# Slot tables of three of the first eight batches built on GpSimd in place of VectorE, at the seam between a cross-attention and an expert layer

## The chip, the cores and the metric

One core of one Trainium2 chip. The metric is the device time of the one launch in microseconds (us), the median of three runs. Five engines work side by side, each through its own instructions in order: PE (TensorE), DVE (VectorE), ACT (ScalarE), POOL (GpSimd) and SP, which issues transfers. They meet only at semaphores.

## The reference, cut to what matters

Six layers follow one another over 64 batches of 128 tokens with 128 channels: attention, cross-attention and a feed-forward layer, then all three kinds again. The change lies where the fifth (the second cross-attention) hands over to the sixth (a mixture of eight experts). The end of the fifth layer:

```python
x = _ln(x + ca, ln2_g, ln2_b)
ff = jax.nn.relu(x @ lin1_w.T + lin1_b) @ lin2_w.T + lin2_b
return _ln(x + ff, ln3_g, ln3_b)
```

The sixth layer first sorts tokens to experts. Each token goes to its two best experts; each expert takes at most 38 tokens of a batch, and a token's place is its position among those that chose the expert:

```python
top_k_logits, expert_indices = jax.lax.top_k(logits, K)          # K = 2
pos = jnp.cumsum(one_hot, axis=0) * one_hot - 1
...
buf = jnp.zeros((E, expert_capacity, Cc), x.dtype)               # 8 experts, 38 places
xr = jnp.repeat(x, K, axis=0)
expert_inputs = buf.at[ei.ravel(), pos.ravel()].add(xr)
```

## The kernel before, in words

**Tiling.** All of x lies in SBUF for the whole run. The cross-attention (`l1_cross`) works on quads, that is, four batches at a time, 16 of them, as a software pipeline: one segment handles the middle of quad c, the beginning of quad h, the end of quad p, and the input of quad l. Every engine has its own hand-written `segment` with the order of its work. The order of the last two segments differs, since h and then c are missing there, and the free places are filled with the first work of the next stage, through the table `after`: "c and not h" is the last segment but one (c = quad 15, p = quad 14), "not c" the last (p = quad 15).

**End of a quad.** PE computes the second linear layer in two halves (`feed`, L2661). DVE adds it to the residual (`third_sum`, L3066), takes the statistics (L3071), POOL turns them into reciprocal roots (`roots(p, 3)`, L2959), DVE normalises (`normalise_third`, L3075, four instructions of 128x128), POOL multiplies by the gain (`gain`, L2992), DVE adds the product to x (`residual`, L3115). POOL also forms the next residual in a product and a sum (`second_residual`, L2980, needed by the next quad's `third_sum`). `gain` comes before `second_residual` in POOL's order.

**Slot tables.** The expert layer (`moe`) takes eight batches per iteration. A batch n needs a 128x304 table `m_disp`: one row per token, a one where one of its two keys equals the column number (304 = 8 experts by 38 places). `slots` (L3543) builds it on DVE in two instructions:

```python
dve.tensor_scalar(d, core.slot, key[:, 0, n:n + 1], None, ALU.is_equal).then_inc(sem["c1"], BATCH)
dve.wait_ge(sem["c1"], i + BATCH * (n + 1))
dve.scalar_tensor_tensor(out=d, in0=core.slot, scalar=key[:, 1, n:n + 1], in1=d, op0=ALU.is_equal,
                         op1=ALU.add).then_inc(sem["disp"], BATCH)
```

The table has two buffers, so `slots(n)` waits until PE has used table n - 2. PE multiplies batch n by its table (`dispatch`, L3289, a matmul of 304 columns that shows as two records), ACT copies the product to `m_xt` (`slots_copy`, L3403). The experts of the first iteration wait for all eight copies (`pe.wait_ge(sem["xt"], i + STEP)`), and start with L3303 and L3306. PE's order in the last segment is: turn quad 15, `dispatch(0)`, `dispatch(1)`, the first linear layer, `dispatch(2)`, `dispatch(3)`, first half of `feed`, `dispatch(4)`, second half of `feed`, `dispatch(5)`, `(6)`, `(7)`.

**DVE's order** in the last segment but one, from the keys on: slots 0 and 1, `third_sum` and statistics of quad 14, slots 2, `normalise_third(14)`, slots 3, `residual(14)`; in the last: slots 4, `third_sum` and statistics of quad 15, slots 5 and 6, `normalise_third(15)`, slots 7, `residual(15)`.

**POOL's order** in the same two segments: `roots(15, 2)`, `add_bias(15)`, `roots(14, 3)`, `gain(14)`, `second_residual(15)`; then `roots(15, 3)`, `gain(15)`, and, once `residual(15)` is done, two memsets of the new stage. The engines enter the new stage only after `residual(15)`.

Later iterations of the expert layer build their tables inside the loop; they are not touched.

Of the kernel before, what the change touches and what calls it, by code (L numbers as in the profile page):

```python
# [6 lines left out]
ALU = mybir.AluOpType  # L7
# [10 lines left out]
P = 128  # L18
# [4 lines left out]
STEP = 32  # L23
UNIT = STEP // STREAMS
BATCH = STEP // PER_ITER
# [2488 lines left out]
def l1_cross(core, psum, before, inp):  # L2514
# [443 lines left out]
    def gpsimd(pool):  # L2958
# [43 lines left out]
        def run(after):  # L3002
            stage.enter(pool)

            def segment(c, h, p, l):
                if l:
                    roots(l, 0)
                if h:
                    first_residual(h, p)
                if c:  # L3010
                    roots(c, 2)
                    add_bias(c)
                if h:
                    weights(h, 0)
                if l:
                    roots(l, 1)
                if p:
                    roots(p, 3)
                if h:
                    weights(h, 1)  # L3020
                if p:
                    gain(p)
                if p and h and not l:
                    pool.wait_ge(core.opened, 6)
                    after["roots"](0)
                    after["roots"](1)
                if c:
                    second_residual(c)

            first = Quad(1, 0)  # L3030
            roots(first, 0)
            roots(first, 1)
            pool.memset(v[1][:], 0.0).then_inc(sem["blank"], 1)
            segments(pool, N_QUADS, segment)
# [3 lines left out]
    def vector(dve):  # L3038
# [82 lines left out]
        def run(after):  # L3121
            stage.enter(dve)

            def segment(c, h, p, l):
                if l:
                    input_statistics(l)
                if h:
                    maximum(h, 0)
                    subtract(h, 0, c)
                if c and not h:  # L3130
                    after["choose"]()
                if c:
                    second_sum(c)
                    second_statistics(c)
                if c and not h:
                    after["keys"]()
                    after["slots"](0)
                    after["slots"](1)
                elif not c and not h:
                    after["slots"](4)  # L3140
                if h:
                    denominators(h, 0)
                    maximum(h, 1)
                    reciprocals(h, 0)
                if p:
                    third_sum(p)
                if h:
                    subtract(h, 1, c)
                if l:
                    first_statistics(l)  # L3150
                if p:
                    third_statistics(p)
                if h:
                    denominators(h, 1)
                    reciprocals(h, 1)
                if l:
                    values_copy(l, c)
                elif c and not h:
                    after["slots"](2)
                elif not c:  # L3160
                    after["slots"](5)
                    after["slots"](6)
                if p:
                    normalise_third(p, 0)
                    normalise_third(p, 1)
                    if h and not l:
                        dve.wait_ge(core.opened, 6)
                        after["statistics"](0)
                        after["statistics"](1)
                    elif c and not h:  # L3170
                        after["slots"](3)
                    elif not c:
                        after["slots"](7)
                    residual(p)
                    if h and not l:
                        after["normalise"](0)
                        after["normalise"](1)
# [18 lines left out]
def moe(core, psum, before, inp, out, early, late):  # L3196
# [12 lines left out]
    SLOTS = E * K  # L3209
# [3 lines left out]
    N = PER_ITER  # L3213
    stage = Stage(core, "m", 6, before)
    sem = sems(stage, "xn xnT_ps xnT logit_ps logit top idx oh diff eexp prob count_ps used pos key "
                          "disp xt_ps xt h_ps h g_ps z act o_ps oT comb ct_ps ct or_ps orow y_ps x_out c1 c2", "stored padded")
    core.place(early)
    ln = LayerNorm(stage, "mln")
    chain = Chain(stage, "chain", STEP)
# [15 lines left out]
    back = core.sb("m_back", [P, 2, N])  # L3235
    disp = core.sb("m_disp", [P, 2, SLOTS])
    xt = core.sb("m_xt", [P, E, N, K])
    assert nc.sbuf_base <= late
    core.place(late)
    comb = core.sb("m_comb", [P, 2, SLOTS + PAD])  # L3240
    comb2 = core.sb("m_comb2", [P, SLOTS])
# [19 lines left out]
    def tensor(pe):  # L3261
# [27 lines left out]
        def dispatch(i, n, bank=2):  # L3289

            pe.wait_ge(sem["disp"], i + BATCH * (n + 1))

            pe.wait_ge(sem["h"] if n < 2 else sem["xt"], i + (0 if n < 2 else BATCH * (n - 1)))
            pe.matmul(psum[:, bank + n % 2, 0:SLOTS], xn[:, n, :], disp[:, n % 2, :], start=True,  # L3294
                      stop=True).then_inc(sem["xt_ps"], BATCH)
# [88 lines left out]
        def lead_dispatch(n):  # L3384
            if n == 0:
                pe.wait_ge(sem["used"], 1 + STEP)
            if n == 1:
                before.last(pe, "u2")
            dispatch(1, n, 0)

        return dict(run=run, input=lambda s: turn_input(1, s), router=lambda: router(1, 2), places=lambda: places(1, 0),
                    logits_read=lambda: pe.wait_ge(sem["logit"], 1 + STEP), dispatch=lead_dispatch)
# [81 lines left out]
    def gpsimd(pool):  # L3474
# [6 lines left out]
                for s in range(STREAMS):  # L3481
                    ln.rsqrt(pool, i, s)

        return dict(run=run, roots=lambda s: ln.rsqrt(pool, 1, s))

    def vector(dve):
        link = lambda ins: chain.link(dve, ins)
# [122 lines left out]
        def lead_keys():  # L3610
            finish(1, 0)
            keys(1)

        return dict(run=run, statistics=lambda s: statistics(1, s), normalise=lambda s: normalise(1, s),
                    choose=lead_choose, keys=lead_keys, slots=lambda n: slots(1, n))

    stage.sync, stage.tensor, stage.scalar, stage.gpsimd, stage.vector = sync, tensor, scalar, gpsimd, vector
    return stage
# [96 lines left out]
```

## Time and profile before

| what | value |
|---|---|
| runs, median of 3 | 2246.45 us (2244.29 to 2246.77) |
| the profiled execution | 2241.7 us |
| its span, first to last instruction | 2239.9 us |
| mean granted TensorE clock | 0.888 |
| PE busy | 1815.3 us (81%) |
| DVE busy | 1730.7 us (77%) |
| ACT busy | 1492.5 us (67%) |
| POOL busy | 1210.9 us (54%) |

The span is one execution under the profiler; all start times below count from its first instruction. The profiled execution's own time is 1.8 us longer than its span and 4.75 us below the median. The page's 40 slices show POOL idle from the 31st on, where the expert layer runs; the seam of the two layers lies near 1660 to 1682 us. A busy share is a mean over six layers with different limits and says nothing of the seam.

### The profile page before, as it was taken

What the parts mean: (1) busy time and instruction counts of PE and PEld (TensorE: products, weight loads), DVE (VectorE), ACT (ScalarE), POOL (GpSimd) and SP (SyncE); (2) the same over time, 40 slices, a digit from 0 to 9 for tenths busy, and PEclk for the clock granted to TensorE, in tenths of its full rate; (3) what the DMA queues carried; (4) which work ended last, traced back from release to release, by engine and by line L of the source; (5) the groups of instructions that cost most, each with busy time, mean ns of one, the idle gap of its engine ahead of it and who ended that gap; (6) DMA issues with size and microseconds to landing.
All of it is one profiled execution on the core that took longest, in us unless ns stands there. A gap on an engine that the chain in (4) does not pass through costs nothing. (4 is left out here: it accounts for less than half of the span.)

```text
span 2239.9 us, 50883 instructions
## 1 busy us (share of the span) xinstructions
PE 1815.3 (81%) x16174; PEld 1331.7 (59%) x16174; DVE 1730.7 (77%) x4052; ACT 1492.5 (67%) x2635; POOL 1210.9 (54%) x1169
## 2 busy tenths in 40 slices
PE   3777777799999964454488589999979999999998
PEld 2565556466666641222255467777757777777776
DVE  5899998688888869999778468888876566565653
ACT  2788888677777744555478567777736666666665
POOL 2556666588888847888677358888840000000000
PEclk8799998899999975555599789999989999999999
DMA  6000000011111012000000000000000000000000
GB/s 170 2 1 0 0 0 1 10 35 23 23 34 23 16 36 78 0 0 0 1 1 0 12 9 7 8 6 6 1 1 1 10 9 9 0 9 9 9 9 10
DMA packets 63113, 32.44 MB, mean 14 GB/s; under 512 B 27736, under 2 KB 59568, under 8 KB 63024
## 3 DMA queue, kind: packets, MB, share of 16 engines
q1 hardware_dynamic: 60576, 30.42, 5.1%
q10 hardware_dynamic: 2448, 0.90, 0.3%
q8 instruction: 47, 0.77, 0.1%
q14 instruction: 42, 0.34, 0.0%
HBM read 27.12 MB, written 4.19 MB: 14 GB/s over the span
## 5 line engine op out<-in xcount | busy, mean ns | idle before, releaser
L3574 DVE SCALAR_TENSOR_TENSOR m_z<-psum,bias_col,m_hb 128x304 f32<-128x304 f32 x256 | 135.1, 532 | 146.3 <-ACT m_hb L3413 130.1
L3413 ACT ACTIVATE m_hb<-psum,bias_col 128x304 f32<-128x304 f32 x256 | 131.2, 512 | 142.0 <-PE psum L3303 139.0
L224 POOL TENSOR_SCALAR mln_ve<-mln_mv 128x4 f32<-128x4 f32 x16 | 3.8, 238 | 410.3 <-DVE mln_mv L202 410.3
L3306 PE MATMUL psum<-m_xt,w_gate 128*128 128x304 f32 x512 | 175.3, 424 | 6.6 <-DVE m_z L3574 6.3
L3303 PE MATMUL psum<-m_xt,w_fc 128*128 128x304 f32 x512 | 175.6, 425 | 0.6 <-ACT m_xt L3405 0.6
L1541 POOL TENSOR_TENSOR x_gated<-x_score,x_gate 128x1232 f32<-128x1232 f32 x64 | 168.8, 2637 | 11.3 <-ACT x_score L1461 6.9
L1468 ACT COPY x_pT<-psum 77x512 f32<-77x512 f32 x256 | 136.0, 581 | 52.2 <-PE psum L1324 50.7
L3315 PE MATMUL psum<-m_hid,w_proj 128*128 128x304 f32 x512 | 170.2, 419 | 0.0
L523 POOL TENSOR_SCALAR_AFFINE_SELECT a_prob<-a_prob 128x1024 f32<-128x1024 f32 x128 | 137.7, 1098 | 47.8 <-ACT a_prob L579 47.0
L573 ACT ACTIVATE a_prob<-psum 128x1024 f32<-128x1024 f32 x128 | 129.9, 1029 | 45.3 <-PE psum L701 27.3
L1548 POOL TENSOR_TENSOR x_gated<-x_gated,x_rden 128x1232 f32<-128x1232 f32 x62 | 139.3, 2247 | 32.3 <-DVE x_rden L1645 27.6
L1324 PE MATMUL psum<-const,x_gated 128*77 128x128 f32 x1024 | 140.4, 281 | 14.7 <-DVE x_gated L1651 9.1
L1324 PEld LDWEIGHTS psum<-const,x_gated 128*77 128x77 f32 x1024 | 117.1, 150 | 50.3 <-issue 20.9
L579 ACT ACTIVATE a_prob<-a_prob 128x1024 f32<-128x1024 f32 x128 | 134.8, 1069 | 0.1
L3306 PEld LDWEIGHTS psum<-m_xt,w_gate 128*128 128x128 f32 x512 | 96.7, 191 | 45.8 <-DVE m_z L3574 13.4
L3420 ACT ACTIVATE m_hid<-m_z 128x304 f32<-128x304 f32 x256 | 114.8, 448 | 8.9 <-DVE m_z L3574 8.5
L3315 PEld LDWEIGHTS psum<-m_hid,w_proj 128*128 128x128 f32 x512 | 96.7, 190 | 32.6
L1799 PE MATMUL psum<-wq,f_xqT 128*128 128x512 bf16 x64 | 37.6, 587 | 88.3 <-DVE f_h L2074 61.8
L3303 PEld LDWEIGHTS psum<-m_xt,w_fc 128*128 128x128 f32 x512 | 90.9, 192 | 23.4 <-ACT m_xt L3405 1.4
L1627 DVE TENSOR_REDUCE x_mx<-psum 128x16 f32<-128x1232 f32 x64 | 91.7, 1432 | 15.6 <-PE psum L1312 15.0
L1639 DVE TENSOR_REDUCE x_den<-x_score 128x16 f32<-128x1232 f32 x64 | 91.3, 1427 | 15.6 <-ACT x_score L1461 15.6
L1633 DVE TENSOR_TENSOR x_score<-psum,x_mx 128x1232 f32<-128x1232 f32 x64 | 92.1, 1438 | 5.0 <-DVE x_mx L1627 1.2
(408 smaller groups left out, 5586.0 us busy)
## 6 DMA issues: line engine op xcount, KB each, us to landing
x_ctx<-in_ctx_dram SPq DMA_DIRECT2D x32, 154.0 KB
x_mask<-in_mask_BxSxS_ik_dram SPq DMA_DIRECT2D x64, 77.0 KB, 2.7
x_resident<-in_x_dram SPq DMA_DIRECT2D x8, 512.0 KB, 7.3
out_dram<-x_resident SPq DMA_DIRECT2D x8, 512.0 KB, 3.2
x_gate<-in_fside_BxSxS_dram SPq DMA_DIRECT2D x16, 154.0 KB, 2.5
w_fc<-in_L_ffn_w_c_fc_dram SPq DMA_DIRECT2D x1, 2048.0 KB, 10.1
w_gate<-in_L_ffn_w_gate_dram SPq DMA_DIRECT2D x1, 2048.0 KB, 15.1
const<-in_const_dram SPq DMA_DIRECT2D x1, 607.0 KB, 6.4
```

Of the source, the lines that this page charges most:

```text
L523: pool.affine_select(out=v, in_=v, compare_op=ALU.is_ge, fill=0.0, base=0, pattern=[[0, 8], [1, P]], channel_multiplier=-1).then_inc(sem[" ...
L573: act.activation(prob[:, m % RING, :], psum[:, b0:b0 + 2, :].rearrange("p g t -> p (g t)"), ACT.Tanh, scale=S_SCALE).then_inc(sem["tanh"], UH)
L579: act.activation(v, v, ACT.Exp, scale=CAP).then_inc(sem["p"], UH)
L1324: ins = pe.transpose(psum[0:NCTX, TURN + j % 2, g * P:(g + 1) * P], gated[:, n % 2, at:at + NCTX], core.ident)
L1468: act.copy(pT[0:NCTX, n % 2, j, :], psum[0:NCTX, TURN + j % 2, :]).then_inc(sem["pT"], 1)
L1541: pool.tensor_tensor(heads(gated[:, n % 2, :]), heads(score[:, n, :]), bc(gate[q.s][:, n, :], 1, H), ALU.mult).then_inc(sem["gated"], UB)
L1548: pool.tensor_tensor(g, g, bc(rden[:, n % 2, :], 2, NCTX), ALU.mult).then_inc(sem["weighted"], UB)
L3303: pe.matmul(psum[:, 2 + k % 2, 0:N * K], core.w_fc[:, e, f * P:(f + 1) * P], rhs, start=True, stop=True).then_inc(sem["h_ps"], PER_STEP)
L3306: pe.matmul(psum[:, 4 + k % 2, 0:N * K], core.w_gate[:, e, f * P:(f + 1) * P], rhs, start=True, stop=True).then_inc(sem["g_ps"], PER_STEP)
L3315: ins = pe.matmul(psum[:, 6 + e % 2, 0:N * K], core.w_proj[:, e, f, :], hid[:, k % 4, :], start=(f == 0), stop=(f == NF - 1))
L3413: act.activation(hb[:, k % 2, :], psum[:, 2 + k % 2, 0:N * K], ACT.Identity, bias=bias[:, fcb + k:fcb + k + 1]).then_inc(sem["h"], PER_STEP)
L3574: dve.scalar_tensor_tensor(out=z[:, k % 2, :], in0=psum[:, 4 + k % 2, 0:N * K], scalar=bias[:, gb + k:gb + k + 1], in1=hb[:, k % 2, :], op ...
```

## The change

Tables 3, 5 and 7 of the first iteration are built on POOL, in three instructions (two compares into two tiles, one addition), with a new tile `m_disp2` (128x304) and two new semaphores, `pool_c` and `pool_disp`. DVE builds tables 0, 1, 2, 4 and 6 as before. On POOL, table 3 stands ahead of `gain(14)`, table 5 behind `second_residual(15)`, table 7 behind `gain(15)`. PE waits for `pool_disp` before the three dispatches. No transfer is added or removed.

```diff
--- before.py
+++ after.py
@@ -3018,14 +3018,20 @@
                     roots(p, 3)
                 if h:
                     weights(h, 1)
+                if p and c and not h:
+                    after["slots"](3)
                 if p:
                     gain(p)
+                if p and not c:
+                    after["slots"](7)
                 if p and h and not l:
                     pool.wait_ge(core.opened, 6)
                     after["roots"](0)
                     after["roots"](1)
                 if c:
                     second_residual(c)
+                if c and not h:
+                    after["slots"](5)
 
             first = Quad(1, 0)
             roots(first, 0)
@@ -3158,7 +3164,6 @@
                 elif c and not h:
                     after["slots"](2)
                 elif not c:
-                    after["slots"](5)
                     after["slots"](6)
                 if p:
                     normalise_third(p, 0)
@@ -3167,10 +3172,6 @@
                         dve.wait_ge(core.opened, 6)
                         after["statistics"](0)
                         after["statistics"](1)
-                    elif c and not h:
-                        after["slots"](3)
-                    elif not c:
-                        after["slots"](7)
                     residual(p)
                     if h and not l:
                         after["normalise"](0)
@@ -3213,7 +3214,7 @@
     N = PER_ITER
     stage = Stage(core, "m", 6, before)
     sem = sems(stage, "xn xnT_ps xnT logit_ps logit top idx oh diff eexp prob count_ps used pos key "
-                          "disp xt_ps xt h_ps h g_ps z act o_ps oT comb ct_ps ct or_ps orow y_ps x_out c1 c2", "stored padded")
+                          "disp xt_ps xt h_ps h g_ps z act o_ps oT comb ct_ps ct or_ps orow y_ps x_out c1 c2", "stored padded pool_c pool_disp")
     core.place(early)
     ln = LayerNorm(stage, "mln")
     chain = Chain(stage, "chain", STEP)
@@ -3235,7 +3236,9 @@
     back = core.sb("m_back", [P, 2, N])
     disp = core.sb("m_disp", [P, 2, SLOTS])
     xt = core.sb("m_xt", [P, E, N, K])
+    disp2 = core.sb("m_disp2", [P, SLOTS])
     assert nc.sbuf_base <= late
+    BY_VECTOR, BY_POOL = (0, 1, 2, 4, 6), (3, 5, 7)
     core.place(late)
     comb = core.sb("m_comb", [P, 2, SLOTS + PAD])
     comb2 = core.sb("m_comb2", [P, SLOTS])
@@ -3289,7 +3292,9 @@
         def dispatch(i, n, bank=2):
 
             pe.wait_ge(sem["disp"], i + BATCH * (n + 1))
-
+            products(i, n, bank)
+
+        def products(i, n, bank):
             pe.wait_ge(sem["h"] if n < 2 else sem["xt"], i + (0 if n < 2 else BATCH * (n - 1)))
             pe.matmul(psum[:, bank + n % 2, 0:SLOTS], xn[:, n, :], disp[:, n % 2, :], start=True,
                       stop=True).then_inc(sem["xt_ps"], BATCH)
@@ -3386,7 +3391,11 @@
                 pe.wait_ge(sem["used"], 1 + STEP)
             if n == 1:
                 before.last(pe, "u2")
-            dispatch(1, n, 0)
+            if n in BY_POOL:
+                pe.wait_ge(sem["pool_disp"], BY_POOL.index(n) + 1)
+            else:
+                pe.wait_ge(sem["disp"], 1 + BATCH * (BY_VECTOR.index(n) + 1))
+            products(1, n, 0)
 
         return dict(run=run, input=lambda s: turn_input(1, s), router=lambda: router(1, 2), places=lambda: places(1, 0),
                     logits_read=lambda: pe.wait_ge(sem["logit"], 1 + STEP), dispatch=lead_dispatch)
@@ -3481,7 +3490,18 @@
                 for s in range(STREAMS):
                     ln.rsqrt(pool, i, s)
 
-        return dict(run=run, roots=lambda s: ln.rsqrt(pool, 1, s))
+        def lead_slots(n):
+            k = BY_POOL.index(n)
+            d = disp[:, n % 2, :]
+            pool.wait_ge(chain.sem, STEP)
+            pool.wait_ge(sem["xt_ps"], 1 + BATCH * (n - 1))
+            pool.tensor_scalar(d, core.slot, key[:, 0, n:n + 1], None, ALU.is_equal).then_inc(sem["pool_c"], 1)
+            pool.tensor_scalar(disp2[:], core.slot, key[:, 1, n:n + 1], None, ALU.is_equal).then_inc(sem["pool_c"], 1)
+            pool.wait_ge(sem["pool_c"], 2 * (k + 1))
+            pool.tensor_tensor(d, d, disp2[:], ALU.add).then_inc(sem["pool_disp"], 1)
+            pool.wait_ge(sem["pool_disp"], k + 1)
+
+        return dict(run=run, slots=lead_slots, roots=lambda s: ln.rsqrt(pool, 1, s))
 
     def vector(dve):
         link = lambda ins: chain.link(dve, ins)
@@ -3611,8 +3631,19 @@
             finish(1, 0)
             keys(1)
 
+        def lead_slots(n):
+            k = BY_VECTOR.index(n)
+            units = BATCH if n != BY_VECTOR[-1] else BATCH * (1 + len(BY_POOL))
+            if n >= 2:
+                dve.wait_ge(sem["xt_ps"], 1 + BATCH * (n - 1))
+            d = disp[:, n % 2, :]
+            dve.tensor_scalar(d, core.slot, key[:, 0, n:n + 1], None, ALU.is_equal).then_inc(sem["c1"], units)
+            dve.wait_ge(sem["c1"], 1 + BATCH * (k + 1))
+            dve.scalar_tensor_tensor(out=d, in0=core.slot, scalar=key[:, 1, n:n + 1], in1=d, op0=ALU.is_equal,
+                                     op1=ALU.add).then_inc(sem["disp"], units)
+
         return dict(run=run, statistics=lambda s: statistics(1, s), normalise=lambda s: normalise(1, s),
-                    choose=lead_choose, keys=lead_keys, slots=lambda n: slots(1, n))
+                    choose=lead_choose, keys=lead_keys, slots=lead_slots)
 
     stage.sync, stage.tensor, stage.scalar, stage.gpsimd, stage.vector = sync, tensor, scalar, gpsimd, vector
     return stage
```

## Rows read from the trace of the kernel before

**Rows 1.** Windows view; from:to, length, busy (count) of PE, PEld, DVE, ACT, POOL, then clock.

```profile
1660.00:1682.00 22.00, 14.33 (x62) 8.69 (x61) 16.21 (x43) 6.46 (x13) 8.70 (x10) 0.88 0.00 1
1682.00:1690.00 8.00, 7.94 (x24) 5.64 (x25) 4.51 (x19) 5.71 (x11) 0.00 (x0) 0.70 0.00 0
```

**Rows 2.** Chain that ended last, 1660 to 1690; start, duration, work.

```profile
1678.70 1.36 DVE m_disp L3550
...
1680.15 1.36 PE psum L3294 x2
...
1681.59 0.42 ACT m_xt L3405
...
1682.06 1.38 PE psum L3303 x2
```

**Rows 3.** Timeline of DVE, 1660 to 1682; start, duration, work, idle before in brackets.

```profile
1664.14 1.12 DVE L3080 TENSOR_SCALAR x_z<-x_u,x_mv,x_rstd 128x128 f32<-128x128 f32 x4 [0.93 <-POOL x_rstd L2966]
...
1665.65 1.35 DVE L3550 SCALAR_TENSOR_TENSOR m_disp<-const,m_key,m_disp 128x304 f32<-128x304 f32 x1
1666.93 1.75 DVE L3119 TENSOR_TENSOR x_resident<-x_resident,x_w 128x512 f32<-128x512 f32 x1
1668.60 1.38 DVE L3548 TENSOR_SCALAR m_disp<-const,m_key 128x304 f32<-128x304 f32 x1
1670.09 0.54 DVE L3550 SCALAR_TENSOR_TENSOR m_disp<-const,m_key,m_disp 128x304 f32<-128x304 f32 x1
1673.35 0.69 DVE L3069 TENSOR_TENSOR x_u<-psum,x_plus 128x512 f32<-128x512 f32 x1 [2.73 <-PE psum L2666]
...
1677.20 1.11 DVE L3080 TENSOR_SCALAR x_z<-x_u,x_mv,x_rstd 128x128 f32<-128x128 f32 x4
...
1679.97 0.68 DVE L3119 TENSOR_TENSOR x_resident<-x_resident,x_w 128x512 f32<-128x512 f32 x1
```

**Rows 4.** Timeline of POOL, 1660 to 1682.

```profile
1662.88 1.23 POOL L2966 TENSOR_TENSOR x_rstd<-x_ve,minus_half 128x4 f32<-128x4 f32 x1 [0.17 <-POOL x_ve L2961]
1665.39 1.27 POOL L2995 TENSOR_TENSOR x_w<-x_z,b_ln_g 128x512 f32<-128x512 f32 x1 [1.29 <-issue]
1666.63 1.50 POOL L2983 TENSOR_TENSOR x_plus<-x_z,b_ln_g 128x512 f32<-128x512 f32 x1
1668.28 1.53 POOL L2985 TENSOR_TENSOR x_plus<-x_plus,b_x_plus 128x512 f32<-128x512 f32 x1
...
1675.93 1.24 POOL L2966 TENSOR_TENSOR x_rstd<-x_ve,minus_half 128x4 f32<-128x4 f32 x1 [0.17 <-POOL x_ve L2961]
1678.45 1.27 POOL L2995 TENSOR_TENSOR x_w<-x_z,b_ln_g 128x512 f32<-128x512 f32 x1 [1.28 <-issue]
```

**Rows 5.** Timeline of PE, 1670 to 1682.

```profile
1670.72 0.75 PE L3294 MATMUL psum<-m_disp,m_xn 128*128 128x304 f32 x2 [1.09 <-issue]
1671.31 1.95 PE L2666 MATMUL psum<-wT,x_hT 128*128 128x128 f32 x16
1676.37 2.28 PE L3294 MATMUL psum<-m_disp,m_xn 128*128 128x304 f32 x4 [3.11 <-issue]
```

**Rows 6.** Tile m_disp, 1656 to 1682; count: shortest/median/longest ns, first and last start.

```profile
L3548 DVE TENSOR_SCALAR m_disp<-const,m_key x8: 343/372/1483, 1657.2 to 1678.2; 128x304 f32<-128x304 f32 x8
L3550 DVE SCALAR_TENSOR_TENSOR m_disp<-const,m_key,m_disp x8: 533/535/1352, 1658.8 to 1678.7; 128x304 f32<-128x304 f32 x8
```

**Rows 7.** POOL groups by shape; count | busy us, mean ns | idle before.

```profile
L523 POOL TENSOR_SCALAR_AFFINE_SELECT a_prob<-a_prob 128x1024 f32<-128x1024 f32 x128 | 137.7, 1098 | 47.8 <-ACT a_prob L579 47.0
...
L2995 POOL TENSOR_TENSOR x_w<-x_z,b_ln_g 128x512 f32<-128x512 f32 x16 | 20.3, 1267 | 16.1 <-issue 16.1
...
L1989 POOL TENSOR_SCALAR f_xqn<-f_xqn 128x512 bf16<-128x512 bf16 x16 | 10.8, 678 | 14.2 <-DVE f_xqn L2122 13.2
...
L2399 POOL TENSOR_SCALAR_AFFINE_SELECT a_wt<-a_wt 128x512 f32<-128x512 f32 x16 | 10.2, 634 | 27.4 <-DVE a_wt L2466 27.4
...
L1029 POOL TENSOR_TENSOR su_bo_rest<-su_bo_rest,su_bo_part 128x128 f32<-128x128 f32 x2 | 0.9, 426 | 0.2
```

## The prediction, on record before the changed kernel ran

> **What bounds the seam now.** I read the kernel from the outside in. First the windows view, for the length of the stretch that the change can reach: 22.0 us from 1660 to 1682, PE busy 14.3 us of it and POOL 8.7 [rows 1]. Seen by itself POOL has much room there, and the expert layer behind it is not touched. No engine is full; what counts is which wait ends last.
>
> Next the chain that ended last, read from its end: the experts' first matmul starts at 1682.06, right behind ACT's copy of batch 7 (1681.59), that behind the matmul on table 7 (1680.15), that behind DVE's second instruction for table 7 (1678.70, 1.36 us) [rows 2]. So table 7 ends the seam.
>
> Then DVE and POOL side by side, because the durations of equal instructions differ. An m_disp instruction takes 0.34 or 0.53 us at its shortest and up to 1.48 and 1.35 at its longest [rows 6]. The long ones are those under which POOL works: table 3's second instruction starts at 1665.65 and ends at 1667.00, 0.34 us after `gain(14)` ends at 1666.66; `residual(14)` ends 0.55 us after POOL's next product; table 4's compare ends 0.17 us after POOL's sum (1669.81 to 1669.98) [rows 3, 4]. POOL's product in between took 1.50 where `gain`, of the same form and size, took 1.27. The two engines do not run such instructions together; they take turns. That is the fact on which everything below rests: work moved to POOL does not lie beside this DVE work, it lies in front of it or behind it.
>
> Last, PE for what waits on what: `dispatch(4)` starts at 1670.72 when table 4 is done (1670.63), the second half of `feed` follows it, and `third_sum(15)` waits for that until 1673.35 [rows 3, 5]. So table 4 is on the path, and before it `residual(14)` and `gain(14)`.
>
> **Price of a table on POOL.** The trace of before has no compare with a column of keys there. The nearest rows are the selects in f32, which also decide per element: 634 ns at 512 columns, 1098 at 1024, so 0.906 ns a column and 0.446 us at 304; and the clip at 512 columns of 16 bits, 0.678 us [rows 7]. I take 0.50, close to the select, whose type is the same, and keep 0.446 and 0.678 as ends. The sum has two full inputs: 426 ns at 128 columns, 1267 at 512, so 0.426 + 176 x 0.00219 = 0.81 us, with 0.43 and 1.27 as outer ends [rows 7]. Between an instruction and one that waits for it POOL needs 0.15 us (1668.13 to 1668.28) [rows 4]. A table is 2 x 0.50 + 0.15 + 0.81 = 1.96 us, from 1.47 to 2.78. DVE paid 0.37 + 0.54, unblocked [rows 6].
>
> The selects show no great price for deciding per element. The Trainium skill (GPSIMD Engine Reference, section 3.1 Elementwise) gives about 12 cycles an element where the GpSimd code branches on data; an estimate from it is 304 x 12 / 1.2 GHz = 3.0 us per compare, and the sum below would then be some +16 us. I go by the selects.
>
> **Step A, table 3 ahead of `gain(14)`.** POOL's roots end at 1664.11 and DVE's four normalisations start at 1664.14 [rows 3, 4]. Table 3's first compare, whose keys and buffer are free by then, starts in the same moment. Both engines now take turns: 1.81 us of POOL instructions and 1.12 of DVE. One after the other they end at 1667.0. Since a DVE instruction that has waited needs only part of its length afterwards (0.34 of 0.54), some 2.5 us is the other end; I take 2.7, so 1666.8, and `gain(14)` 0.13 later, at 1666.9 in place of 1665.39: +1.5. Table 3 itself is done about when it was before (1667.00), so PE gains nothing there. Taken back: POOL's product no longer waits for table 3 on DVE, 1.50 becomes 1.27, -0.23. Given again: table 5's first compare now stands right behind `second_residual`, in front of DVE's second instruction for table 4, which ends after 0.50 + 0.34 in place of the 0.65 from 1669.98 to 1670.63, +0.2. Table 4, `dispatch(4)`, `feed`, `third_sum(15)` and the statistics come 1.5 us later.
>
> **Step B, table 5 off DVE.** `normalise_third(15)` starts at 1677.20, and the roots that it needs end at 1677.17 [rows 3, 4]. Tables 5 and 6 on DVE were hidden under the roots, so taking one away gains 0. On POOL, `roots(15, 3)` now stands behind table 5, which ends near 1674, while the statistics come near 1676.9: hidden, with about 3 us to spare. The next residual, later by 1.5 us, is ready near 1671.3, well before `third_sum(15)`.
>
> **Step C, table 7 behind `gain(15)`.** Before, table 7 was built while `gain` ran: from the end of the normalisation (1678.31) to the end of the table (1680.06) 1.75 us [rows 2, 3]. After: 0.14 to `gain`, 1.27 for it [rows 4], 1.96 for the table, and `residual(15)` takes its turn between the compares, 0.55 less the 0.15 that POOL waits anyway, so 0.4. Together 3.77, that is +2.0. The matmul (1.36), the copy (0.42) and the start of the experts follow unchanged. `residual(15)` and the entry into the next stage come later too, but before the copy. No transfer moves; the waits on PE name another semaphore and cost nothing by themselves.
>
> **Sum.** 1.5 + 0 + 2.0 = +3.5 us. On the profiled execution that is 2241.7 + 3.5 = 2245.2; it ran 4.75 us below the median of the runs, so for the median 2246.45 + 3.5 = 2250.0. What a measurement of this kernel can tell from no change is about 0.2%, 4.5 us; +3.5 is 0.16%, inside it, on the slower side.
>
> **Rivals.**
>
> *The compare is dear.* Its excess over 0.50 counts five times: two compares in A, one in front of table 4, two in C. The total passes +4.5 from 0.70 us per compare. At 1.0 us it is 3.5 + 2.5 = +6.0, 2252.5, slower. For it: no row shows a compare against a key per partition on POOL. Against it: the clip of 512 columns needs 0.678 [rows 7]. Chance 0.24.
>
> *The turns cost less.* With 0.446 per compare and 0.58 for the sum (half way down to the 128-column row) a table is 1.62 us, 0.34 less in A and C each; the turns in A end at the 2.5 us, -0.2; the compare in front of table 4, and `residual(15)` in C, slip into pauses, -0.2 and -0.4. 3.5 - 0.68 - 0.8 = +2.0, 2248.4. For it: the row of the select. Against it: all three blocked rows of DVE ended only behind POOL. Chance 0.20.
>
> *PE keeps its clock.* The granted clock is 0.70 from 1682 to 1690, 0.88 before [rows 1], and a pair of 304-column matmuls takes 0.75 us at 1670.72, 1.36 at 1680.15 [rows 2, 5]: the lower level, 1.2 GHz, came after PE's idle time of 3.11 us. After the change `dispatch(5)` can follow `feed` at once. Were the full clock kept, the last pair would save 0.6 and the 8 us up to 1690 0.30 x 8 = 2.4: +0.5, 2246.95. Against it: PE's pause before `dispatch(7)` grows by the 2 us of step C, so it loses the clock there. Chance 0.04.
>
> **How the numbers follow.** The forecast has 0.49, of which 0.04 lie above +4.5; something that no row shows and that makes it faster by over 0.2%, 0.03. Nothing in the seam could pay back so much: the forecast would have to be wrong by 8 us in 22. Faster 0.03; same 0.45 + 0.20 + 0.04 = 0.69; slower 0.24 + 0.04 = 0.28. Range: the low end is the cheap case, +2.0, less the 2.2 us that the lowest of the three runs lies under their median, 2246.2. The high end is the dear compare, +6.0, and 0.5 for runs and stricter turns, 2253.0. That leaves out less than 2 in 10.
>
> **What would show it.** In the changed profile: three new groups on POOL near 0.5, 0.5 and 0.8 us; `normalise_third(14)` stretched from 1.12 to over 2 us; `gain(14)` starting near 1666.9; table 4 done near 1672.1; `third_sum(15)` near 1674.9; `normalise_third(15)` still starting with the end of the roots; table 7 done near 1683.6 and the first expert matmul near 1685.6. It is wrong if POOL's compares run beside DVE's normalisations, if `gain(14)` starts before 1666, or if the expert layer behind takes up the delay.

## The result, and the profile after

The changed kernel takes 2253.74 us, median of 8 runs (2250.32 to 2255.07), against 2246.67 for the kernel before, also 8 runs (2242.23 to 2249.3). The ratio is 1.0032, 95% interval 1.0021 to 1.0043: slower by 7.1 us, by 4.7 to 9.7. The forecast was 2250.0, range 2246.2 to 2253.0: right about the side, too small by half. The forecast lay inside what a measurement can tell from no change; the change came out slower beyond that, an outcome to which the prediction gave a chance of 0.28.

The profiled execution after the change has a span of 2252.1 us, 12.2 more than the one before. That is not all the change's. The seam can be measured by itself, from PE's count of places (its first matmul on m_oh, ahead of every changed instruction) to the experts' first matmul; I call this stretch the ruler. Before, it starts here and ends with the row at 1682.06 of [rows 2]: 28.64 us. The timeline of PE before (start, duration, work, idle time before it):

```profile
1653.42 0.23 PE L3284 MATMUL psum<-m_oh,until 128*128 128x64 bf16 x1 [2.13 <-DVE m_oh L3516]
```

And PE after the change:

```profile
1660.46 0.23 PE L3287 MATMUL psum<-m_oh,until 128*128 128x64 bf16 x1 [1.21 <-DVE m_oh L3536]
...
1679.52 0.75 PE L3299 MATMUL psum<-m_disp,m_xn 128*128 128x304 f32 x2 [2.64 <-issue]
1680.11 3.04 PE L2666 MATMUL psum<-wT,x_hT 128*128 128x128 f32 x16
...
1692.67 1.35 PE L3299 MATMUL psum<-m_disp,m_xn 128*128 128x304 f32 x2 [5.65 <-issue]
1694.58 1.38 PE L3308 MATMUL psum<-m_xt,w_fc 128*128 128x304 f32 x2 [0.56 <-ACT m_xt L3414]
```

The ruler after is 1694.58 - 1660.46 = 34.12 us, +5.48. The profiled execution was already 7.0 us late when the seam began (1660.46 against 1653.42), with the same instructions up to there; over all the profiled executions in this document this start wanders between 1653.42 and 1662.81, while from the experts' first matmul to the last instruction they take 557.5 to 557.9 us (556.3 in the last kernel below). So the ruler tells what the change does to the seam. It repeats to 0.1 us where `feed(15)` keeps its clock (28.58 to 28.65 below). Where the clock falls there, as shown further down, the scatter is larger: two more executions of the changed seam, in kernels whose only addition is spare work on POOL far behind it, gave 34.35 and 34.02. The totals tell what a user sees, with intervals of 4 to 6.5 us.

POOL after the change, to be read against [rows 4]:

```profile
1671.08 1.13 POOL L3498 TENSOR_SCALAR m_disp<-const,m_key 128x304 f32<-128x304 f32 x1
1672.20 1.14 POOL L3499 TENSOR_SCALAR m_disp<-const,m_key 128x304 f32<-128x304 f32 x1
1673.43 0.82 POOL L3501 TENSOR_TENSOR m_disp<-m_disp 128x304 f32<-128x304 f32 x1
1674.38 1.27 POOL L2995 TENSOR_TENSOR x_w<-x_z,b_ln_g 128x512 f32<-128x512 f32 x1
1675.61 1.27 POOL L2983 TENSOR_TENSOR x_plus<-x_z,b_ln_g 128x512 f32<-128x512 f32 x1
...
1678.53 1.10 POOL L3498 TENSOR_SCALAR m_disp<-const,m_key 128x304 f32<-128x304 f32 x1
...
1688.34 1.26 POOL L2995 TENSOR_TENSOR x_w<-x_z,b_ln_g 128x512 f32<-128x512 f32 x1 [1.28 <-issue]
1689.58 1.06 POOL L3498 TENSOR_SCALAR m_disp<-const,m_key 128x304 f32<-128x304 f32 x1
1690.62 1.04 POOL L3499 TENSOR_SCALAR m_disp<-const,m_key 128x304 f32<-128x304 f32 x1
1691.74 0.82 POOL L3501 TENSOR_TENSOR m_disp<-m_disp 128x304 f32<-128x304 f32 x1
```

A compare takes 1.04 to 1.14 us, not 0.50, the sum 0.82, as worked out. A table is 3.0 to 3.2 us instead of 1.96. `gain(14)` starts 3.27 us after the start of `normalise_third(14)`; before it was 1.25.

DVE after the change, to be read against [rows 3]:

```profile
1671.11 1.32 DVE L3086 TENSOR_SCALAR x_z<-x_u,x_mv,x_rstd 128x128 f32<-128x128 f32 x4 [0.93 <-POOL x_rstd L2966]
1675.74 1.68 DVE L3125 TENSOR_TENSOR x_resident<-x_resident,x_w 128x512 f32<-128x512 f32 x1 [3.31 <-issue]
...
1678.82 0.60 DVE L3642 SCALAR_TENSOR_TENSOR m_disp<-const,m_key,m_disp 128x304 f32<-128x304 f32 x1
1683.24 0.69 DVE L3075 TENSOR_TENSOR x_u<-psum,x_plus 128x512 f32<-128x512 f32 x1 [3.82 <-PE psum L2666]
...
1687.09 1.11 DVE L3086 TENSOR_SCALAR x_z<-x_u,x_mv,x_rstd 128x128 f32<-128x128 f32 x4 [0.93 <-POOL x_rstd L2966]
1689.69 0.94 DVE L3125 TENSOR_TENSOR x_resident<-x_resident,x_w 128x512 f32<-128x512 f32 x1 [1.48 <-issue]
```

`normalise_third(14)` runs beside two compares in 1.32 us, 0.20 longer than before: the compares do not shut it out. Table 4's second instruction takes 0.60 beside a compare, against 0.54, and `residual(15)` 0.94 against 0.68. The sums and products still do shut out: `residual(14)` takes 1.68 under the product at 1675.61. `third_sum(15)` comes 12.13 us after the start of `normalise_third(14)`, against 9.21 before. From there to `normalise_third(15)` it is 3.85 us in both.

The windows view after the change, with the columns of [rows 1]; the sixth number behind the length, after the five busy times, is the granted clock:

```profile
1677.00:1679.40 2.40, 0.00 (x0) 0.00 (x0) 2.30 (x3) 0.00 (x0) 2.38 (x2) 1.00 0.00 0
1680.10:1683.10 3.00, 3.00 (x18) 2.99 (x17) 0.00 (x0) 0.41 (x1) 1.37 (x2) 0.61 0.00 0
...
1692.70:1697.70 5.00, 4.44 (x8) 2.62 (x9) 0.61 (x2) 2.37 (x4) 0.23 (x2) 0.50 0.00 2
1698.20:1704.00 5.80, 5.43 (x24) 3.77 (x23) 4.99 (x25) 4.41 (x9) 1.24 (x2) 1.00 0.00 0
```

PE waits 2.64 us for table 4 with the full clock (1.00) still granted, and in the second half of `feed(15)` behind it the clock is 0.61 on average, so that it falls to the lower level, 1.2 GHz, on the way: 3.04 us instead of 1.95. At the experts' start it is 0.50, and full again from 1698.2; the pairs there take 1.35 and 1.38 us, as before the change (1.36 and 1.38 [rows 2]).

### The profile page after: what moved, and what is told of

The parts are those of the page before. It is cut to its first block and busy times, and to the rows that moved or that the text cites. A ratio compares the mean times of both kernels' runs of the same rounds, so it can differ in the third digit from the quotient of the medians.

```text
span 2252.1 us, 50876 instructions
## 1 busy us (share of the span) xinstructions
PE 1808.2 (80%) x16165; PEld 1329.6 (59%) x16174; DVE 1729.3 (77%) x4046; ACT 1492.2 (66%) x2635; POOL 1218.8 (54%) x1178
```

## The experiments

All are compared by the ruler (one profiled execution each) and by the ratio of totals to the kernel before.

| kernel | ruler, us | against before | ratio of totals, 95% interval |
|---|---|---|---|
| before | 28.64 | | |
| changed | 34.12 | +5.48 | 1.0032 (1.0021 to 1.0043) |
| changed, spare instructions behind POOL's last work (two kernels) | 34.35, 34.02 | +5.71, +5.38 | one run each |
| no table on POOL | 28.58 | -0.06 | 1.0010 (1.0001 to 1.0020) |
| table 5 only | 28.65 | +0.01 | 0.9992 (0.9983 to 1.0001) |
| table 7 only | 31.23 | +2.59 | 1.0009 (0.9999 to 1.0018) |
| table 3 only | 32.03 | +3.39 | 1.0016 (1.0005 to 1.0027) |
| one compare per table | 30.94 | +2.30 | 1.0000 (0.9989 to 1.0012) |
| five spare matmuls | 34.45 | +5.81 | 1.0022 (1.0007 to 1.0036) |
| two spare matmuls | 33.06 | +4.42 | 1.0017 (1.0007 to 1.0027) |
| two operations per compare | 36.41 | +7.77 | 1.0040 (1.0026 to 1.0054) |
| earlier tables on DVE | 26.13 | -2.51 | 0.9996 (0.9986 to 1.0006) |
| earlier tables, spare matmuls | 26.17 | -2.47 | 0.9986 (0.9976 to 0.9996) |

### One table at a time

The four kernels keep the new tile, the two semaphores and the split waits of PE, and differ in who builds which table; the calls on DVE stand at their old places. The edit, cut, here for table 5:

```diff
+                    elif c and not h:
+                        after["slots"](3)
+                    elif not c:
+                        after["slots"](7)
                     residual(p)
...
-    BY_VECTOR, BY_POOL = (0, 1, 2, 4, 6), (3, 5, 7)
+    BY_VECTOR, BY_POOL = (0, 1, 2, 3, 4, 6, 7), (5,)
...
+            if n not in BY_POOL:
+                return
             k = BY_POOL.index(n)
```

No table on POOL. 

> The ruler for all of these: the time from PE's first matmul on m_oh (the counting of places, ahead of every changed instruction) to the experts' first matmul; before 28.64 us, after 34.12, +5.48. Here all eight tables are on VectorE again, at their old places, but the new tile, the two new semaphores and the split waits of PE stay. Theory 'seam' (the loss is made by the three tables on POOL, between those two points): ruler 28.6 within 0.3, total against the kernel before 0 within 2 us. Rival 'layout' (part of the loss comes from what else changed in the program, since the profiled execution after the change was already 7 us late when the seam began): ruler 28.6 as well, but total +2 to +5 us.

The ruler is back, 28.58. The total is 0.1% up, at the edge of its interval, where "layout" asked for +2 to +5.

Table 5. 

> Only table 5 on POOL. Theory 'seam': tables 5 and 6 on VectorE were hidden under the roots of quad 15, and POOL's compares hardly hold up VectorE (a normalisation beside them took 1.32 in place of 1.12), so ruler 28.6 to 28.9, total 0 to +0.3. By the prediction on record (engines take turns) +0.2. Rival 'VectorE was the bound': ruler 27.6 to 28.2, since 1 us of VectorE work is gone. 'Layout': total +2 or more with the same ruler.

Ruler 28.65: 1 us of work taken off DVE in the last segment is worth nothing, since the roots end the wait there; and three POOL instructions of 3.0 us, with nothing on the path behind them, cost nothing. Its program has the same tile and semaphores, and its total is not above the kernel before. So "layout" is not borne out: the totals less the ruler's part scatter on both sides of zero (some +2 us for no table on POOL, -2 for table 5).

Table 7. 

> Only table 7 on POOL, behind gain(15). Theory 'seam': from the start of normalise_third(15) to the end of table 7 it was 2.85 us before and 5.47 after, so ruler +2.6, 31.2; total +2.6. Rival 'the residual is what is late' (the next stage is entered after residual(15), not after table 7): ruler +0.9, since the residual moves less. 'Layout': total +5 or more.

The ruler is 31.23, as "seam" had it; it is table 7, not `residual(15)`, that ends the seam.

Table 3. 

> Only table 3 on POOL, ahead of gain(14). Theory 'seam': gain(14) 2.0 us later against normalise_third(14), table 4 1.8 later, and 1.1 more because the second half of feed(15) falls into the lower clock (3.04 in place of 1.95): ruler 31.5, total +2.9. Rival 'the clock has nothing to do with it' (feed half stays 1.95): ruler 30.4, total +1.8. The three single tables then add up to the +5.5 of the ruler, or do not.

The ruler is 32.03, 0.5 above "seam": `gain(14)` starts at 13.98 us on the ruler (before 11.97), table 4 is done at 18.96 (17.21), and the second half of `feed(15)` takes 3.58 us. The three single tables add up to 0.01 + 2.59 + 3.39 = 5.99 against 5.48 together; the difference is about that of the half feed, 3.58 alone (mean granted clock 0.53) and 3.04 with all three (0.61). How long it takes scatters with the clock: in the two further executions of the changed seam it was 3.25 (0.56) and 2.93 (0.63).

### What the compare costs

> The changed kernel, with 24 spare instructions on POOL behind its last work of the run, where POOL is idle: a TENSOR_SCALAR of 128x152 and 128x304 each as a compare with a column of numbers, a compare with a constant, a product with a column, a product with a constant, three times over; their result is used by nothing. In the seam a compare with a column of 304 took 1.04 to 1.13 us where I had taken 0.50. Theory 'the compare is the price': both compares near 1.04 at 304, both products near 0.45. Rival 'the column operand is the price': compare and product with a column near 1.04, both with a constant near 0.45. Rival 'every TENSOR_SCALAR in f32 costs this': all four near 1.04. At 152 columns about 0.6 for the dear ones if the price is by the column, 1.0 if it is by the instruction.

The spare instructions, one of four lines:

```diff
+                    for put in (lambda: pool.tensor_scalar(disp2[:, 0:w], core.slot[:, 0:w], p, None, ALU.is_equal),
```

The groups of POOL by shape (count, busy us, mean ns, idle before); L3495 compares with a column, L3496 with a constant, L3497 multiplies with a column, L3498 with a constant:

```profile
L3495 POOL TENSOR_SCALAR m_disp<-const,minus_half 128x304 f32<-128x304 f32 x3 | 3.3, 1096 | 0.3
...
L3497 POOL TENSOR_SCALAR m_disp<-const,minus_half 128x304 f32<-128x304 f32 x3 | 3.2, 1050 | 0.3
L3496 POOL TENSOR_SCALAR m_disp<-const 128x304 f32<-128x304 f32 x3 | 3.0, 1004 | 0.2
L3498 POOL TENSOR_SCALAR m_disp<-const 128x304 f32<-128x304 f32 x3 | 2.9, 971 | 0.2
...
L3495 POOL TENSOR_SCALAR m_disp<-const,minus_half 128x152 f32<-128x152 f32 x3 | 2.0, 674 | 0.2
...
L3496 POOL TENSOR_SCALAR m_disp<-const 128x152 f32<-128x152 f32 x3 | 1.8, 587 | 0.2
```

The third theory holds: every TENSOR_SCALAR of this kind costs about 1 us at 304 columns, the column operand adds under 0.1, the compare as such next to nothing. From 152 to 304 columns the compare with a column grows by 0.42, that is 2.8 ns a column; the rest, 0.25, is per instruction.

> The changed kernel with seven spare forms of 304 columns behind POOL's last work, three times over, their results used by nothing: the clip (two operations with constants) in f32, the clip in 16 bits, one product in 16 bits, the compare with a column from f32 into 16 bits, the select in f32, a product of two full-size f32 operands of which one is a repeated column, and a sum of two f32 tiles. All four one-operation TENSOR_SCALARs in f32 took 0.97 to 1.10 us at 304 columns. Theory 'type' (TENSOR_SCALAR on POOL is dear in f32 and cheap in 16 bits): clip in f32 1.0 or more, both 16-bit forms 0.50 to 0.55, the compare into 16 bits in between. Rival 'number of operations' (one operation is dear, two with constants cheap): clip 0.5 in both types, product in 16 bits 1.0. In both the select is 0.45 and the sum 0.82; the repeated column 0.7 to 0.8, below the 1.05 of the same product as TENSOR_SCALAR.

```diff
+                for put in (lambda: pool.tensor_scalar(t, core.slot, 6.0, -6.0, ALU.min, ALU.max),
...
+                            lambda: pool.tensor_scalar(half[:], half[:], 6.0, None, ALU.mult),
```

L3497 is the clip in f32, L3498 in 16 bits, L3499 the product in 16 bits, L3500 the compare into 16 bits, L3501 the select, L3503 the repeated column, L3504 the sum:

```profile
L3500 POOL TENSOR_SCALAR m_half<-const,minus_half 128x304 bf16<-128x304 f32 x3 | 3.2, 1079 | 0.3
...
L3499 POOL TENSOR_SCALAR m_half<-m_half 128x304 bf16<-128x304 bf16 x3 | 3.1, 1043 | 0.2
...
L3504 POOL TENSOR_TENSOR m_disp<-const,m_disp 128x304 f32<-128x304 f32 x3 | 2.2, 723 | 0.2
L3503 POOL TENSOR_TENSOR m_disp<-const,minus_half 128x304 f32<-128x304 f32 x3 | 2.1, 695 | 0.2
L3498 POOL TENSOR_SCALAR m_half<-m_half 128x304 bf16<-128x304 bf16 x3 | 1.4, 474 | 0.3
...
L3501 POOL TENSOR_SCALAR_AFFINE_SELECT m_disp<-m_disp 128x304 f32<-128x304 f32 x3 | 1.3, 445 | 0.2
L3497 POOL TENSOR_SCALAR m_disp<-const 128x304 f32<-128x304 f32 x3 | 1.3, 442 | 0.3
```

Not the type: the product costs 1.04 in 16 bits as well, and the clip 0.44 in f32. Both rows that I had leaned on, the clip and the select, belong to cheap forms. A product with a repeated column as a second full operand (0.70) is cheaper than the same product as TENSOR_SCALAR (1.05).

That pointed to the number of operations, so both compares of the changed kernel got a second one (the first is shown):

```diff
-pool.tensor_scalar(d, core.slot, key[:, 0, n:n + 1], None, ALU.is_equal)
+pool.tensor_scalar(d, core.slot, key[:, 0, n:n + 1], 1.0, ALU.is_equal, ALU.mult)
```

> The changed kernel with both compares on POOL given a second operation, a product with 1.0, which changes no value. On POOL a TENSOR_SCALAR of 304 columns with one operation took 0.97 to 1.10 us, in f32 and in 16 bits, with two constants 0.44 (f32) and 0.47 (16 bits). Theory 'number of operations': the compare falls to 0.45 to 0.55, a table from 3.0 to 1.8 us; gain(14) and table 7 each 1.1 to 1.2 earlier than in the changed kernel, and table 4 comes early enough that the second half of feed(15) may or may not keep the clock: ruler 30.6 to 31.9, against 34.12 of the changed kernel and 28.64 of the kernel before; total +2 to +3.3. That is the case that the forecast on record had in mind (+3.5 at 0.50 per compare). Rival 'the column operand or the compare keeps the dear path': 1.05 as before, ruler 34.

A miss for both sides. The same groups of POOL, the first and the second compare of a table:

```profile
L3498 POOL TENSOR_SCALAR m_disp<-const,m_key 128x304 f32<-128x304 f32 x3 | 4.7, 1565 | 0.2
L3499 POOL TENSOR_SCALAR m_disp<-const,m_key 128x304 f32<-128x304 f32 x3 | 3.9, 1298 | 0.0
```

The compare became dearer, 1.30 at its shortest, and the ruler went up to 36.41. So two operations as such are not cheap; a clip by two constants is. This compare kept its column operand, so whether the short form needs minimum and maximum, or two constants, was not separated. As a third length of table the run still serves: a table takes 3.55 to 4.06 us instead of 2.98 to 3.17, table 7 ends 1.2 later against `normalise_third(15)`, and `third_sum(15)` comes 1.1 later on the ruler. Half of that 1.1 is the longer table (`dispatch(4)` starts 0.6 later); the rest is `dispatch(4)` itself, which now ran at the lower clock, 1.35 us in place of 0.75.

### Length or place

> The changed kernel, but on POOL only the first compare of tables 3, 5 and 7 is made; the second compare and the sum are left out, so tokens of these three batches go to their first expert only. Theory 'length' (the loss is the 3.0 us that a table takes on POOL, twice on the path): gain(14) about 0.2 later than before, table 7 0.7 later, the second half of feed(15) back at 1.95; ruler 29.5 to 29.9, total +1.0. Rival 'place' (any POOL instruction ahead of gain(14) and behind gain(15) disturbs the turns of VectorE and POOL): ruler 31 or more.

```diff
-            pool.tensor_scalar(d, core.slot, key[:, 0, n:n + 1], None, ALU.is_equal).then_inc(sem["pool_c"], 1)
-            pool.tensor_scalar(disp2[:], core.slot, key[:, 1, n:n + 1], None, ALU.is_equal).then_inc(sem["pool_c"], 1)
-            pool.wait_ge(sem["pool_c"], 2 * (k + 1))
-            pool.tensor_tensor(d, d, disp2[:], ALU.add).then_inc(sem["pool_disp"], 1)
+            pool.tensor_scalar(d, core.slot, key[:, 0, n:n + 1], None, ALU.is_equal).then_inc(sem["pool_disp"], 1)
```

The ruler is 30.94, between the two. "Length" is right part by part: `gain(14)` 0.26 later than before, table 4 0.06, table 7 0.7 against its normalisation. What it missed is PE:

```profile
1668.38 1.95 PE L2666 MATMUL psum<-wT,x_hT 128*128 128x128 f32 x16
1673.29 0.75 PE L3299 MATMUL psum<-m_disp,m_xn 128*128 128x304 f32 x2 [2.97 <-issue]
1673.88 3.48 PE L2666 MATMUL psum<-wT,x_hT 128*128 128x128 f32 x16
```

The first half of `feed(15)` starts 1.8 us earlier on the ruler than before (12.46 against 14.27), since table 3 is ready sooner; table 4 is not, so PE's pause ahead of `dispatch(4)` grows from the 1.09 of [rows 5] to 2.97, and as in the changed kernel the second half is slow behind it, 3.48 instead of 1.95. The parts add up: 0.06 + 0.7 + 1.53, against +2.30. That the earlier table 3, through the pause, cost these 1.5 us is read from the rows; no run filled the pause of this kernel.

### The clock in the pause

> The changed kernel, with five spare matmuls of 512 columns on PE between the first half of feed(15) and dispatch(4), where PE waits 2.64 us for table 4; their result is used by nothing. Theory 'clock': the second half of feed(15) ran at the lower clock because PE had waited; with the pause filled it takes 1.95 in place of 3.04, third_sum(15) comes 1.1 earlier, ruler 33.0, total +6. Rival 'the clock fell for another reason': feed half stays 3.0, ruler 34.1; or the spare matmuls end behind table 4 and the ruler grows.

```diff
+                        for _ in range(5):
+                            pe.matmul(psum[:, S_BANK + 3, :], core.w["x_l1"][:, 0:P], zT[2][:], start=True, stop=True)
                         after["dispatch"](4)
```

The feed half was back at 1.95, but the ruler was 34.45, not 33.0: five matmuls took 4.5 us, not the 2.3 I had worked out (a matmul of 512 columns shows as two records), so `dispatch(4)` came at 20.56 instead of 19.06 on the ruler. With two:

> The changed kernel with two spare matmuls of 512 columns in the pause of PE ahead of dispatch(4), in place of five. Five took 4.4 us and pushed dispatch(4) back by 1.5, but the second half of feed(15) behind them was back at 1.95 us. Theory 'clock': two take 1.8 us and end before table 4 is done, dispatch(4) stays at 19.06 on the ruler, feed's second half takes 1.95 in place of 3.04, third_sum(15) 1.0 to 1.1 us earlier, ruler 33.0 to 33.1. Rival 'two are too few to keep the clock': feed's second half 2.5 to 3.3 and ruler 33.6 to 34.3.

The ruler is 33.06, as "clock" had it. PE behind the spare matmuls, and the windows view of them and of the feed half:

```profile
1680.25 0.75 PE L3301 MATMUL psum<-m_disp,m_xn 128*128 128x304 f32 x2 [0.93 <-issue]
1680.84 1.95 PE L2666 MATMUL psum<-wT,x_hT 128*128 128x128 f32 x16
...
1677.50:1679.30 1.80, 1.80 (x5) 0.51 (x4) 1.80 (x2) 0.00 (x0) 1.66 (x3) 1.00 0.00 0
1680.80:1682.80 2.00, 2.00 (x18) 1.96 (x17) 0.00 (x0) 0.41 (x1) 1.40 (x2) 1.00 0.00 0
```

With PE at work until 0.93 us before `dispatch(4)` the clock stays at 1.00, the feed half takes 1.95, and 1.06 us of the 5.48 are gone (0.96 and 1.29 against the two further executions of the changed seam). Two matmuls that compute nothing are worth a microsecond. The executions without spare matmuls in that pause fit: the six with a pause of 0.64 to 1.16 us ahead of `dispatch(4)` have the feed half at 1.95, the six with 2.58 to 2.97 at 2.93 to 3.58.

### Earlier tables on DVE

DVE waits for roots and gains in the seam, so the tables can be built there without POOL. From the kernel before, cut:

```diff
                 elif not c and not h:
-                    after["slots"](4)
+                    after["slots"](5)
+                    after["slots"](6)
...
                 elif c and not h:
                     after["slots"](2)
+                    after["slots"](3)
                 elif not c:
-                    after["slots"](5)
-                    after["slots"](6)
+                    after["slots"](7)
...
                     elif c and not h:
-                        after["slots"](3)
-                    elif not c:
-                        after["slots"](7)
+                        after["slots"](4)
                     residual(p)
```

> The kernel before with all tables on VectorE, three of them at earlier places: table 3 in front of normalise_third(14), table 4 between that and residual(14), tables 5 and 6 in front of third_sum(15), table 7 between the statistics of quad 15 and normalise_third(15). Theory 'the tables wait in the wrong places' (VectorE waits for roots and gains, POOL is no help): table 4 is done 2 us earlier, dispatch(4) and feed follow, table 7 is done before gain(15), and the seam ends with residual(15); ruler 25.0 to 25.8, total -3.0 to -3.6, faster than both kernels. Rival 'turns': table 4's two instructions wait for gain(14) and the product behind it, and push residual(14) and the next residual's sum back, so third_sum(15) waits for that: ruler 27.5 to 28.6, total 0 to -1.

The ruler is 26.13, 2.5 us less than before, a little short of the 25.0 to 25.8. DVE's timeline shows why:

```profile
1667.07 1.12 DVE L3080 TENSOR_SCALAR x_z<-x_u,x_mv,x_rstd 128x128 f32<-128x128 f32 x4
1668.37 1.40 DVE L3547 TENSOR_SCALAR m_disp<-const,m_key 128x304 f32<-128x304 f32 x1 [0.18 <-PE psum L3293]
1669.87 1.35 DVE L3549 SCALAR_TENSOR_TENSOR m_disp<-const,m_key,m_disp 128x304 f32<-128x304 f32 x1
1671.15 1.75 DVE L3119 TENSOR_TENSOR x_resident<-x_resident,x_w 128x512 f32<-128x512 f32 x1
...
1674.68 0.68 DVE L3069 TENSOR_TENSOR x_u<-psum,x_plus 128x512 f32<-128x512 f32 x1
...
1681.11 0.69 DVE L3119 TENSOR_TENSOR x_resident<-x_resident,x_w 128x512 f32<-128x512 f32 x1 [1.48 <-issue]
```

Table 4 (1668.37 and 1669.87) takes two turns of 1.4 behind `gain(14)` and the product after it, and so does `residual(14)`; but it no longer stands behind `residual(14)`, and `third_sum(15)` comes 1.67 earlier on the ruler. Table 7 is hidden, and the experts start 0.75 us after `residual(15)`. The total, 0.9996, cannot tell this from no change.

With spare matmuls in the pause that is left:

```diff
                         after["dispatch"](7)
+                        after["spare"](4)
...
+        def spare(times):
+            for _ in range(times):
+                pe.matmul(psum[:, 7, :], xn[:, 0, :], xnT[:, 0:4 * P], start=True, stop=True)
```

> The kernel with the earlier tables on VectorE (ruler 26.13, total 0.9996 of the kernel before), with four spare matmuls of 512 columns on PE behind dispatch(7), in its pause of 4.1 us before the experts. Theory 'clock': the pause lets PE fall to the lower level, so the experts' first pairs take 1.22 to 1.35 us in place of 0.68; with the pause filled they take 0.68 from the start, the ruler stays 26.1, and some 0.6 to 2 us are saved behind it, as far as ACT's two table loads let PE run; total -3 to -4.5 us against the kernel before, 0.998 to 0.9987. Rival 'ACT sets the pace there': pairs at 0.68, but the experts' fourth pair comes no earlier, total as without, -1 to -2.5.

PE, with the spare matmuls, the experts' first and eighth pair and the first pair of the projection, then DVE:

```profile
1679.16 3.60 PE L3393 MATMUL psum<-m_xnT,m_xn 128*128 128x512 f32 x8
1683.47 0.75 PE L3303 MATMUL psum<-m_xt,w_fc 128*128 128x304 f32 x2 [0.72 <-POOL m_oT L3483]
...
1688.25 0.78 PE L3306 MATMUL psum<-m_xt,w_gate 128*128 128x304 f32 x2 [0.96 <-DVE m_z L3578]
1688.87 0.68 PE L3315 MATMUL psum<-m_hid,w_proj 128*128 128x304 f32 x2
...
1687.66 0.97 DVE L3578 SCALAR_TENSOR_TENSOR m_z<-psum,bias_col,m_hb 128x304 f32<-128x304 f32 x2 [0.19 <-DVE m_comb L3566]
```

The experts' pairs run at 0.68 to 0.75 from the start, where the earlier tables alone need 1.35 and the kernel before 1.38 [rows 2]. The projection starts 31.57 us after the count of places; with the earlier tables alone it was 32.56, before 35.16. So 1.0 of the 2 us came through up to there. The rival did not come true: the fourth pair starts 1.5 us earlier than without the spare matmuls. What holds the eighth is not ACT but DVE: it waits 0.96 us for an `m_z`, which DVE starts only at 1687.66, behind its own `m_comb` instructions. From the experts' first matmul to the last instruction this kernel takes 556.3 us, at least 1.2 less than any other here. The total is 0.9986 (0.9976 to 0.9996), some 3 us faster than the kernel before and, by the two ratios, some 10 than the changed one. By itself a total of this size would be weak, since with no table on POOL and the seam unchanged it was 0.1% up; here the ruler and the stretch behind it go the same way.

## Why the prediction was wrong

**Price of a table: the term that failed.** "I take 0.50, close to the select": it is 1.04 to 1.14. The sum of the two tiles was right (0.81, measured 0.82); the gap ahead of it is 0.09, not 0.15. The dear compare was named as a rival, with 0.24 and 2252.5 at 1.0 us. Its price came true, and the range ended 0.7 us below the median. That its +6.0 comes near the +5.48 of the ruler is partly luck: it counts turns with `normalise_third(14)` that were not taken, and leaves out the clock. The two rows that I called nearest were near in size and type, but of other forms, and their upper end of 0.678 was taken for a bound. The estimate of 3.0 us per compare was no better: a compare with a column costs hardly more than a product with one (1.10 and 1.05). What the seam would take at 0.50 no run shows, since the compare with a second operation became dearer.

**Step A**: +1.5 forecast for table 4, +1.75 measured, but for partly wrong reasons. "They take turns", the fact on which the prediction rested, was read from POOL's products and sums and carried over to compares, for which there was no row. The turns with `normalise_third(14)` were not taken: compares and normalisations ran side by side (1.32 us), which by the forecast's own test made it wrong. The longer compares outweighed that. The 0.23 given back by the product came (1.50 to 1.27); the 0.2 behind table 5's compare was 0.06. What A left out is the clock, a second term that failed: the prediction looked for it only ahead of the experts and put it at nothing in `feed(15)`, where the longer pause ahead of `dispatch(4)` cost 1.1 us, shown by the two spare matmuls. It does not hang on the price alone: with one compare per table the half feed was slow as well (3.48). So `third_sum(15)` moved by 2.9, not 1.5.

**Step B**: 0 forecast, 0 measured, twice: 3.85 us from `third_sum(15)` to the normalisation in both profiles, and table 5 alone leaves the ruler at 28.65.

**Step C**: +2.0 forecast, +2.62 measured, by the same term: two compares at 1.05 instead of 0.50 are 1.1 more, and the 0.4 for `residual(15)` between them did not come, since it runs beside a compare.

**Sum**: 1.75 + 1.1 + 0 + 2.6 = 5.45, against 5.48 on the ruler. The total says 7.1 with an interval from 4.7; what lies between, if anything, is not settled: no table on POOL is 0.1% up with the ruler unchanged, table 5 alone 0.1% down.

**The rivals**: of the cheaper case, the turns did cost less beside the compares, but a compare took 1.04 or more, not its 0.446, and that outweighed them. "PE keeps its clock" went the other way: the clock was lost once more than before.

## What to carry to other kernels

Moving work to an engine with idle time pays nothing when it lands ahead of that engine's own work on the path: ask for each moved piece which wait it used to hide under, and what it stands in front of now. A price taken from a row of another form is a guess even when size and type fit; a spare instruction in an idle stretch of the same kernel measures it in one run. And a pause of TensorE is a cost of its own, since the work behind it can fall into the lower clock: in the runs here an earlier or a later table changed one half of a matmul group from 1.95 to as much as 3.58 us.

## What the runs showed of the hardware that was not expected

- On GpSimd the time of a TENSOR_SCALAR of 128x304 hangs on its form: 0.44 us for a clip by two constants in f32, 0.97 to 1.10 with one operation, 1.30 for a compare followed by a product.
- GpSimd's compares hold up VectorE little (four normalisations 1.32 us instead of 1.12, an addition 0.94 instead of 0.68), while beside a GpSimd product of two tiles the same addition took 1.68.
- Two matmuls that compute nothing, 1.9 us in a pause, kept TensorE's clock at 1.00 and gave back 1.06 us.
